# Value products of two attention steps issued together, scores and weights alternated between

### What does this kernel compute?

```python
scores = jnp.einsum('bhqd,bhkd->bhqk', q, k) * scale
...
attn = jax.nn.softmax(scores + bias, axis=-1)
out = jnp.einsum('bhqk,bhkd->bhqd', attn, v)
out = jnp.transpose(out, (0, 2, 1, 3)).reshape(b, t, dim)
return out @ w_out + b_out
```

### What was edited?

The value products of steps are issued two steps at a time, at the start of each odd step (for the steps two and three back). Odd steps keep their order of weight and score products; even steps issue score, weight, score, weight and so on. A turned bank's wait is taken from the start of the round.

```diff
--- before.py
+++ after.py
@@ -61,6 +61,7 @@
 VROW = VSTEP * (HEADS - 1) + 32
 PROB_SETS = 4
 BURST_LAG = 2
+SCORES_AHEAD = (((0,), (1,), (2,), (3,)), ((), (), (0, 1, 2), (3,)))
 EVAC_PV_AT = QUAD * BURST_LAG - 1
 RMS_EPS = float(np.finfo(np.float32).eps)
 LN_EPS = 1e-5
@@ -926,6 +927,7 @@
 
 
             tbank_turns = [0]
+            turns_ahead = {}
 
             def tbank():
 
@@ -958,7 +960,7 @@
                 if kt == 0 and n == 0:
                     pe.wait_ge(v_back[b % 2], 16 * (b // 2) + 16)
                 if kt == 0:
-                    pe.wait_ge(S.tbank_free, tbank_turns[0])
+                    pe.wait_ge(S.tbank_free, turns_ahead[N])
                 pe.wait_ge(S.p_ready, QUAD * step + QUAD)
                 for g in range(QUAD):
                     lo = VSTEP * (QUAD * (n // 2) + g)
@@ -1028,22 +1030,22 @@
                 N, kt = step // NT, step % NT
                 b, n = N // HALVES, N % HALVES
                 unit, pair = QUAD * step, 16 + LEAD + 2 * step
-                if step >= BURST_LAG:
+                scores = [(pair + i // 2, i % 2) for i in range(4)] if pair < 16 * HALVES * B else []
+                if kt == 0:
+                    turns_ahead[N] = tbank_turns[0]
+                if kt % 2 == 1 and step > BURST_LAG:
+                    pv_burst(step - BURST_LAG - 1)
                     pv_burst(step - BURST_LAG)
-                weight_matmul(unit)
-                weight_matmul(unit + 1)
-                if kt == SHIFT_AT and N < B * HALVES - 1:
-                    shift_transpose(N + 1)
-                if b >= 1:
-                    after_attention(b - 1, n, kt)
-                if pair < 16 * HALVES * B:
-                    score_matmul(pair, 0)
-                    score_matmul(pair, 1)
-                    score_matmul(pair + 1, 0)
-                weight_matmul(unit + 2)
-                if pair < 16 * HALVES * B:
-                    score_matmul(pair + 1, 1)
-                weight_matmul(unit + 3)
+                for u, scores_ahead in enumerate(SCORES_AHEAD[kt % 2]):
+                    if u == 2:
+                        if kt == SHIFT_AT and N < B * HALVES - 1:
+                            shift_transpose(N + 1)
+                        if b >= 1:
+                            after_attention(b - 1, n, kt)
+                    for i in scores_ahead:
+                        if scores:
+                            score_matmul(*scores[i])
+                    weight_matmul(unit + u)
                 if kt == TURN_AT and N > 0:
                     pv_transpose(N - 1)
             for step in range(NT * HALVES * B - BURST_LAG, NT * HALVES * B):
```

### Where does the old version spend its time?

How to read it: one execution, slowest core, us unless ns; L and a number is a source line. 1 busy time by engine, 2 the same in 40 slices (tenths; PEclk the granted TensorE clock), 3 DMA queues, 4 the chain that set the end, 5 groups by cost and what they waited for, 6 DMA issues and landing times.

```text
span 1547.2 us, 21289 instructions
## 1 busy us (share of the span) xinstructions
PE 1419.8 (92%) x7543; PEld 636.2 (41%) x7543; DVE 1075.0 (69%) x2056; ACT 863.2 (56%) x1751; POOL 275.5 (18%) x409
## 2 busy tenths in 40 slices
PE   6999898899789988999999999999999999985786
PEld 3656564565556554222223332233322333322353
DVE  6766568738755577888888879888888888843023
ACT  6555235415531322677777777777777767773142
POOL 2211121102111203000000110511104111043452
PEclk9979899889979988999999999999999999998899
DMA  4070000200010922111101111011101100000135
GB/s 122 13 193 14 1 1 14 100 1 1 24 77 1 165 100 100 37 22 21 22 2 22 39 22 22 26 25 40 22 13 27 26 1 2 1 5 26 42 99 172
DMA packets 47344, 64.45 MB, mean 42 GB/s; under 512 B 9731, under 2 KB 34894, under 8 KB 45399
## 3 DMA queue, kind: packets, MB, share of 16 engines
q1 hardware_dynamic: 44166, 58.84, 14.7%
q0 software_dynamic: 3072, 4.25, 0.8%
HBM read 33.08 MB, written 32.03 MB: 42 GB/s over the span
## 4 chain that ended last, share of the span: by engine, by line
PE 59%; DVE 6%; ACT 2%; issue 2%; POOL 1%; DMA 1%; DVEq 0%; ACTq 0%; POOLq 0%
PE ps L591 57%; DVE smax L2046 2%; PE ps L584 1%; ACT space L1417 1%; POOL expert_in L1609 1%; DVE st L1759 1%; ACT space L1438 0%; PE ps L940 0%; DVE x_all L1777 0%; ACT space L1459 0%; PE ps L1072 0%; DMA shift_rows<-shiftT 0%; DMA space<-expert_in 0%; DVE x L1995 0%; DVE mv L1764 0%
## 5 line engine op out<-in xcount | busy, mean ns | idle before, releaser
L591 PE MATMUL ps<-space 128*32 128x512 f32 (+5 forms) x4608 | 846.8, 476 | 32.5 <-DVE space L1901 12.9
L2046 DVE TENSOR_REDUCE smax<-ps 128x1 f32<-128x1024 f32 x512 | 605.3, 1220 | 119.0 <-PE ps L591 113.0
L1417 ACT ACTIVATE space<-ps 128x512 f32<-128x512 f32 x1024 | 555.3, 594 | 211.1 <-PE ps L591 210.5
L591 PEld LDWEIGHTS ps<-space 128*32 128x32 f32 (+5 forms) x4608 | 248.8, 109 | 604.3 <-ACT space L1417 328.8
L1510 POOL TENSOR_SCALAR eps_sum<-mv 128x4 f32<-128x4 f32 x32 | 7.3, 229 | 614.9 <-DVEq L1766 614.5
L1272 ACT ACTIVATE btok<-ps 128x128 f32<-128x128 f32 x32 | 8.9, 278 | 148.5 <-PE ps L591 68.2
L591 PE MATMUL ps<-ones,ident 128*128 128x512 bf16 x271 | 73.2, 423 | 15.9 <-POOLq L1613 12.3
L591 PE MATMUL ps<-w_exp,space 128*128 128x128 f32 x512 | 81.6, 311 | 0.0
L591 PEld LDWEIGHTS ps<-w_exp,space 128*128 128x128 f32 x512 | 69.9, 213 | 16.1 <-issue 15.9
L1860 DVE SCALAR_TENSOR_TENSOR space<-space,conv_w 128x512 f32<-128x512 f32 x96 | 71.2, 750 | 2.3
L1609 POOL DMA_INDIRECT expert_in<-space,slot x64 | 62.9, 983 | 36.4 <-issue 19.3
(11 more groups left out here) (252 smaller groups left out, 1490.3 us busy)
## 6 DMA issues: line engine op xcount, KB each, us to landing
q_rows<-space SPq DMA_DIRECT2D x24, 256.0 KB, 2.4
k_rows<-space SPq DMA_DIRECT2D x24, 256.0 KB, 2.9
space<-k_rows SPq DMA_DIRECT2D x16, 384.0 KB, 5.3
space<-q_rows SPq DMA_DIRECT2D x16, 384.0 KB, 6.8
expert_out<-x_all SPq DMA_DIRECT2D x2, 2048.0 KB, 19.3
space<-expert_out SPq DMA_DIRECT2D x4, 1024.0 KB, 8.6
v_rows<-space SPq DMA_DIRECT2D x4, 668.0 KB, 3.6
space<-v_rows SPq DMA_DIRECT2D x4, 668.0 KB, 6.5
```

What stands on the lines that cost most here:

```text
L591: return nc.tensor.matmul(out, lhsT, rhs, start=first, stop=last)
L1417: nc.scalar.activation(prob[:, QUAD * (step % PROB_SETS) + unit % QUAD, :], bank(STB + unit % 2), ACT.Exp)\
L2046: v.tensor_reduce(smax[:, N % 2, i:i + 1], ps[:, b0:b0 + 2, :].rearrange("p k n -> p (k n)"), AX.X, ALU.max).then_inc(S.s_max, 1)
```

### What were the times without the change?

| what | before |
|---|---|
| median of 3 runs | 1550.31 us (1549.33 to 1551.26) |
| profiled execution | 1548.93 us |
| its span | 1547.2 us |
| TensorE matmul (PE) busy | 1419.8 us, 92% |
| VectorE (DVE) busy | 1075.0 us, 69% |
| ScalarE (ACT) busy | 863.2 us, 56% |
| GpSimd (POOL) busy | 275.5 us, 18% |
| row maxima on VectorE | 512, mean 1220 ns |
| exps on ScalarE | 1024, mean 594 ns |

### Did it help?

The kernel now needs 4.3% more time.

| what | before | after |
|---|---|---|
| median | 1550.73 us (1549.23 to 1553.69, 8 runs) | 1617.69 us (1612.92 to 1621.59, 8 runs) |
| ratio, 95% interval | | 1.0431 (1.0415 to 1.0446) |
| span of the profiled execution | 1547.2 us | 1614.3 us |
| PE matmul busy | 92% | 88% |
| DVE busy | 69% | 66% |

What follows compares the result with a forecast made beforehand. It took the row maxima, instead of TensorE's throughput, to bound the kernel after the change: 122 pairs x 0.57 = 70 us, less perhaps 5 for transposes in gaps, so 1550 + 65 = 1615 us, range 1585 to 1640.

Steps and rivals of the forecast that it cites:

- each consumer holds only two results ahead: Attention stage: TensorE busy for all 85 us, ScalarE and VectorE buffering two banks of weight products and two pairs of score banks.
- Joining two bursts: Value products: one of two switches goes, about 0.1 us exposed load each side; two bursts take about 1.9 us, not 2.0.
- the rival: Attention loop: two buffers per consumer suffice, TensorE stays the limit, 0.2 us saved 128 times: 1525 us; chance of faster 0.06.
- the maxima then set the pace: After the double burst: second score pair of the even step waits for the second maximum; 6.35 us for two steps, against 5.78.
- The exp chain: Exps after the double burst: alone they would give 6.0 us for two steps.
- 122 pairs of steps: Pairs of steps carrying scores, among 256 steps: each loses 0.57 us, 70 us in all.
- transposes in the gaps: Even steps: transposes that fall into TensorE's new gaps give back perhaps 5 us.

### Why was the prediction right?

The forecast was 1615 us, in 1585 to 1640, slower with 0.88; measured were 1617.69 us. The main cause of the loss is that TensorE, after a double burst (the value products of two steps in a row), waits for row maxima: VectorE then has only two pairs of score banks to read from, and two steps take 6.32 us instead of 5.78. The mechanism and the size for two steps were forecast; that the total came within 3 us is in part luck, as told below. The steps, one by one:

- **TensorE is full before, but each consumer holds only two results ahead.** Shown. TensorE's matmuls were busy for 85.00 of 85 us before and for 78.92 in the same stretch after. With maxima and exps both cut to half their elements (57% and 65% of their time), the changed kernel took 1531 us instead of 1618, while the kernel before gained only 19 us by the same cuts. So the loss is made of waits for the consumers and not of work on TensorE. Quite full TensorE was not: by these cuts a step of the kernel before fell from 2.89 to 2.84 us, and each of the last 11, which have no score products, from 2.88 to 2.46 us.
- **Joining two bursts saves about 0.1 us.** The double burst lasts 1.85 us from its first load to that of the next product, two single ones 2 x 1.00, so it is 0.15 us. The prediction had two sizes for it, 0.1 us in its sum and 0.2 us in the rival; the measured one lies between. The page "TensorEngine Tiling (Array Packing)" of the Trainium skill, under Key Properties, says that changing the tiling mode drains the array. The trace agrees, as far as it can show it: one such change fewer in each direction, 0.15 us less; it does not part a drain from the weight loads.
- **The main cause: the maxima then set the pace.** During the burst VectorE finishes its two pairs and idles 1.09 us; afterwards two maxima of 1.22 us stand between the first scores and the free banks for the second score pair of the even step. Forecast, counted from the start of the burst: first maximum at 2.98 us, two done at 5.34, the next burst at 6.35 (its terms, 5.34 + 4 x 0.22 + 0.1, add up to 6.32). Measured: 2.93, 5.29, and 6.32 us, against 5.78 for two steps before. With maxima that read one bank of two (0.69 instead of 1.22 us) two steps took 5.91 to 5.98 us and the kernel 1577.5 us, so 40 of the 67 us come back when the maxima are short. With the exps alone cut from 595 to 387 ns two steps stayed at 6.32 us and the kernel took 1605.6 us.
- **The exp chain is just behind, at 6.0 us.** Shown by the same cut of the maxima: 5.91 to 5.98 us for two steps, every weight product of the even step waiting for an exp. That is why short maxima alone don't bring back all: the second limit stands 0.4 us behind the first.
- **122 pairs of steps at 0.57 us more are 70 us, less about 5 us that transposes in the gaps give back.** The pair cost 6.32 - 5.78 = 0.54 us, so 66 us. A round is 8 steps, four such pairs, and a round without work for the sequence before grew by 2.0 us and not by 4 x 0.54 = 2.16: the transpose of the shift (of the row maxima, once a round) made its step 0.21 us longer before (3.10 against 2.89) and fits into a gap now, while the four transposes of the finished sums add 0.44 us in both kernels. The rounds with more work grew by anything from 1.4 to 3.7 us (25.0 to 26.4, 25.8 to 29.5). From the first to the last transpose of the shift, 120 pairs, the kernel lost 59.0 us, 1.6 of them in a stretch of 3.4 us in which the granted clock was 0.50. So the gaps gave back 120 x 0.54 - 57.4 = 7.4 us rather than 5.
- **What the sum left out.** Behind the last of these transposes the kernel lost 7.6 us more, for which the forecast had nothing. There the last steps have no score products, and the exps set the pace, 5.90 instead of 5.77 us for two steps. In three of the double bursts there the granted clock was 0.50, the 1.2 GHz level, for 3.4 us each; they took 3.38, 2.93 and 3.26 us instead of 1.85, together 4.0 us. What brought the falls of the clock is open, and the remaining 3 us were not followed. These 7.6 us and the 1.6 us above make up for a pair sized 0.03 us too high and for the larger gain in the gaps, and that is why the total fits so closely.
- **The rival, that two buffers suffice and a switch of 0.2 us is saved in each pair, at 1525 us.** It holds only with both consumers cut to half, and not in every pair: of the four pairs of a round three are then shorter than in the kernel before with the same cuts (5.53 against 5.68 us where no transpose comes in), and the one with the four transposes of the finished sums is longer (6.20 against 6.12). Even then the time was that of the kernel before with the same cuts, 1531 against 1529 us.
- **What of the diff costs.** The prediction spoke of the burst and left open what the alternation of score and weight products in even steps does. The double burst with the old order in even steps took 1626.0 us (ratio 1.0496), the alternation with single bursts 1565.6 us (1.0088). So the joined bursts are the cause, and the alternation costs 15 us without them and saves some 8 us with them. The latter was not expected. In the traces 3 us of it are the pair with the transpose of the shift, once a round, that takes 6.33 instead of 6.39 us, and 1.6 us are one stretch of lower clock less; the rest is not located. The earlier count for the turned bank's wait was part of every changed kernel and not measured alone.

A wait is read here from two rows together: a maximum of 1.22 us that starts at 748.42 ends at 749.64, and the load that waits for it comes at 749.70. "PSUM — Partial Sum Buffer" of the Trainium skill, in "Summary: rules for kernel authors", has TensorE write to another bank than the one being read, guarded by a semaphore for each bank; this kernel does so. From the read's end to the next load only 0.06 us pass. What costs is that there are only two places to go to.

### What carries over to other kernels?

A fully busy engine is a reason to remove work from it only if its consumers stay fed while it does something else. Before joining two bursts, add up how long the consumers can live from their buffers (here two exps of 0.54 us or two maxima of 1.18 us, against a burst of 1.85 us and then 0.43 or 1.08 us until the first new result is there), and then the chain that starts after the burst: first result, the consumer's time for as many results as there are buffers, the products that follow. If that sum exceeds the producer's own time for the period, it is the new period; here 6.35 us were forecast from one step of the trace before, and 6.32 measured.

### What was not expected of the hardware?

Cutting an exp of 128x512 to 128x256 took its mean from 595 to 387 ns, and a maximum of 1024 columns cut to 512 went from 1219 to 691 ns. Halving the elements thus leaves 65% and 57% of the time, which matters when smaller pieces are considered as a remedy. The saving of a switch, 0.15 us in a pair, did not reach the total even with both consumers short: from the first to the last transpose of the shift the changed kernel was 3.6 us faster (715.6 against 719.2 us), where 120 x 0.15 would be 18 us.

The granted clock fell to 0.50, the 1.2 GHz level, for 3.4 us at a time in kernels whose TensorE waits: four times in the attention of the changed kernel, five times with the double burst and the old order of even steps, three times with short maxima, once with short exps. It did not fall once from 622.6 to 1417.9 us in the kernel before, nor in the attention, once it was under way, with the alternation alone or with both cuts. Each such stretch inside a round cost 1.6 us, so two rounds with the same work can differ by that much. What brought the falls was not tested.
